# Loads from one queue with W1 ahead of x of graph 1, and a new order of operations at both ends of a two-layer graph network

## The diff under test

All loads come from SyncE. W is loaded whole ahead of adj of graph 1, and W1 ahead of x of graph 1, of gamma, beta and b. The instructions written out before the loop (first graphs) and after it (last graphs) stand in another order on all engines; among other things T0(0) on TensorE now follows the sum of W1's squares, Y1b(0) precedes Y1a(0), and T0(1) follows Y0(0). The steps of the loop are unchanged, but for one wait taken from do_inv that applied outside of the loop only. Numbers in brackets are graphs; NG is 128. The diff, cut to its core:

```diff
@@ -306,13 +306,13 @@
 
             load_adj(0)
             load_x(0)
-            load_weight(0, raw_w0, W, range(2, KI))
+            load_weight(0, raw_w0, W, range(KI))
             load_adj(1)
+            load_weight(1, raw_w1, W1T, range(KI))
             load_x(1)
             for col, src in ((gam, gamma), (bet, beta)):
                 sp.dma_start(col[:, :], src).then_inc(s_small, 16)
             load_row(b_all, b, s_b)
-            load_weight(1, raw_w1, W1T, range(KI))
             load_adj(2)
             load_x(2)
             load_weight(2, raw_w2, W2T, range(KH))
@@ -323,15 +323,15 @@
 
             next_adj(4)
             next_x(4)
+            next_x(5)
             next_adj(5)
             next_adj(6)
-            next_x(5)
             store(0)
             next_adj(7)
             next_x(6)
             next_adj(8)
+            next_x(7)
             store(1)
-            next_x(7)
             store(2)
             next_adj(9)
 
@@ -395,9 +395,11 @@
                              first=(s_wh[1], s_wl[1]) if at_step(i, g, 0) else None).then_inc(s_y1[0], 1)
 
             def do_Y1b(g, i=0):
+                pe.wait_ge(s_t1h, upto(i, g))
                 pe.wait_ge(s_t1l, upto(i, g))
                 wait(pe, s_x1, i, g + 1)
-                with_weights(Y1[1][:, :], t1h, t1l, w1h, w1l, KI, slice(CH, 2 * CH)).then_inc(s_y1[1], 1)
+                with_weights(Y1[1][:, :], t1h, t1l, w1h, w1l, KI, slice(CH, 2 * CH),
+                             first=(s_wh[1], s_wl[1]) if at_step(i, g, 0) else None).then_inc(s_y1[1], 1)
 
             def do_ROW(g, i=0):
                 m = g % 2
@@ -491,39 +493,39 @@
                 do_Y1a(b_, i)
                 do_AT(f, i)
 
-            do_AT(0); do_AT(1); do_DEG(0); do_ROW(0)
+            do_AT(0); do_DEG(0); do_P(0); do_AT(1)
             weight_sum(0, slice(0, KI))
-            do_P(0); do_T0(0); do_AT(2)
+            do_ROW(0); do_DEG(1); do_P(1); do_AT(2)
             weight_sum(1, slice(KI, 2 * KI))
+            do_T0(0)
             beta_row(range(0, 2))
-            do_Y0(0); do_T0(1); do_ROW(1); do_DEG(1)
+            do_ROW(1); do_Y0(0)
             beta_row(range(2, 4))
-            do_AT(3); do_P(1)
-            beta_row(range(4, 8)).then_inc(s_vps, 1)
-            do_ROW(2); do_T1(0)
+            do_T0(1)
+            beta_row(range(4, 6))
+            do_AT(3); do_ROW(2)
+            beta_row(range(6, 8)).then_inc(s_vps, 1)
             weight_sum(2, slice(2 * KI, 2 * KI + KH))
-            do_Y0(1); do_Y1a(0); do_Y1b(0); do_T0(2); do_AT(4); do_Y0(2); do_T1(1); do_T2(0); do_DEG(2)
-            do_Y1a(1); do_P(2); do_Y1b(1); do_T0(3); do_Y2(0); do_Y0(3); do_T1(2); do_ROW(3); do_DEG(3)
-            do_AT(5); do_T2(1); do_P(3); do_Y1a(2); do_ROW(4); do_Y1b(2); do_T0(4); do_Y2(1); do_T1(3)
-            do_DEG(4); do_Y0(4); do_T2(2); do_P(4); do_AT(6); do_Y1a(3); do_Y1b(3); do_AT(7); do_T0(5)
-            do_ROW(5); do_Y2(2); do_T1(4); do_Y0(5); do_DEG(5); do_T2(3); do_P(5); do_Y1a(4); do_AT(8)
+            do_Y0(1); do_T1(0); do_DEG(2); do_Y1b(0); do_Y1a(0); do_T0(2); do_AT(4); do_Y0(2); do_T1(1)
+            do_P(2); do_T2(0); do_Y1a(1); do_Y1b(1); do_T0(3); do_Y2(0); do_Y0(3); do_DEG(3); do_T1(2)
+            do_AT(5); do_P(3); do_ROW(3); do_T2(1); do_Y1a(2); do_Y1b(2); do_T0(4); do_ROW(4); do_Y2(1)
+            do_AT(6); do_DEG(4); do_T1(3); do_P(4); do_Y0(4); do_T2(2); do_Y1a(3); do_Y1b(3); do_T0(5)
+            do_AT(7); do_ROW(5); do_Y2(2); do_DEG(5); do_T1(4); do_Y0(5); do_P(5); do_T2(3); do_Y1a(4)
+            do_AT(8)
             steady(ENG.PE, step)
-            do_Y1b(NG - 6); do_ROW(NG - 4); do_T0(NG - 4); do_Y2(NG - 7); do_T1(NG - 5); do_DEG(NG - 4)
-            do_Y0(NG - 4); do_T2(NG - 6); do_P(NG - 4); do_Y1a(NG - 5); do_ROW(NG - 3); do_Y1b(NG - 5)
-            do_T0(NG - 3); do_Y2(NG - 6); do_T1(NG - 4); do_AT(NG - 1); do_DEG(NG - 3); do_Y0(NG - 3)
-            do_Y1a(NG - 4); do_P(NG - 3); do_T2(NG - 5); do_Y1b(NG - 4); do_ROW(NG - 2); do_T0(NG - 2)
-            do_Y2(NG - 5); do_T1(NG - 3); do_Y0(NG - 2); do_T2(NG - 4); do_DEG(NG - 2); do_Y1a(NG - 3)
-            do_P(NG - 2); do_Y1b(NG - 3); do_T0(NG - 1); do_ROW(NG - 1); do_Y2(NG - 4); do_T1(NG - 2)
-            do_Y0(NG - 1); do_Y1a(NG - 2); do_T2(NG - 3); do_Y1b(NG - 2); do_DEG(NG - 1); do_P(NG - 1)
+            do_Y1b(NG - 6); do_ROW(NG - 4); do_T0(NG - 4); do_Y2(NG - 7); do_T1(NG - 5); do_Y0(NG - 4)
+            do_Y1a(NG - 5); do_T2(NG - 6); do_DEG(NG - 4); do_Y1b(NG - 5); do_T0(NG - 3); do_P(NG - 4)
+            do_ROW(NG - 3); do_Y2(NG - 6); do_T1(NG - 4); do_Y0(NG - 3); do_Y1a(NG - 4); do_DEG(NG - 3)
+            do_T2(NG - 5); do_P(NG - 3); do_Y1b(NG - 4); do_T0(NG - 2); do_AT(NG - 1); do_ROW(NG - 2)
+            do_Y2(NG - 5); do_T1(NG - 3); do_DEG(NG - 2); do_Y0(NG - 2); do_Y1a(NG - 3); do_T2(NG - 4)
+            do_Y1b(NG - 3); do_P(NG - 2); do_ROW(NG - 1); do_T0(NG - 1); do_Y2(NG - 4); do_T1(NG - 2)
+            do_Y0(NG - 1); do_T2(NG - 3); do_Y1a(NG - 2); do_Y1b(NG - 2); do_DEG(NG - 1); do_P(NG - 1)
             do_Y2(NG - 3); do_T1(NG - 1); do_T2(NG - 2); do_Y1a(NG - 1); do_Y1b(NG - 1); do_Y2(NG - 2)
             do_T2(NG - 1); do_Y2(NG - 1)
...
         @block.scalar
         def _(act):
-            for j in range(2):
-                act.dma_start(raw_w0[:, j, :], W[j * 128:(j + 1) * 128, :]).then_inc(s_raw_w[0][j], 16)
-
             def square_sum(n, raw, unused, blocks):
...
 
             do_rsum(0); do_A_hi(0)
-            square_sum(0, raw_w0, w0h, range(0, 4))
-            do_rsum(1); do_h0_hi(0); do_P_hi(0); do_A_hi(1); do_h0(0)
+            square_sum(0, raw_w0, w0h, range(0, 1))
+            do_P_hi(0)
+            square_sum(0, raw_w0, w0h, range(1, 4))
+            do_h0_hi(0); do_A_hi(1); do_h0(0)
             square_sum(1, raw_w1, w1h, range(0, 1))
+            do_rsum(1)
             split_hi(0, raw_w0, w0h, range(0, 1))
-            square_sum(1, raw_w1, w1h, range(1, 2))
+            square_sum(1, raw_w1, w1h, range(1, 3))
+            do_P_hi(1)
+            square_sum(1, raw_w1, w1h, range(3, 4))
+            split_hi(0, raw_w0, w0h, range(1, 2))
+            do_rsum(2)
+            split_hi(0, raw_w0, w0h, range(2, 3))
             do_t0h(0)
-            square_sum(1, raw_w1, w1h, range(2, 4))
-            split_hi(0, raw_w0, w0h, range(1, 3))
+            split_hi(0, raw_w0, w0h, range(3, 4))
             square_sum(2, raw_w2, w2h, range(0, 1))
-            split_hi(0, raw_w0, w0h, range(3, 4))
-            do_h0_hi(1); do_h0(1)
+            do_h0_hi(1)
             split_hi(1, raw_w1, w1h, range(0, 1))
             square_sum(2, raw_w2, w2h, range(1, 2))
-            split_hi(1, raw_w1, w1h, range(1, 2))
-            do_rsum(2); do_t0h(1)
+            do_h0(1)
             square_sum(2, raw_w2, w2h, range(2, 3))
             do_A_hi(2)
-            split_hi(1, raw_w1, w1h, range(2, 3))
             square_sum(2, raw_w2, w2h, range(3, 4))
-            do_xh(0)
-            square_sum(2, raw_w2, w2h, range(4, 5))
-            do_xh_hi(0)
-            square_sum(2, raw_w2, w2h, range(5, 8))
-            do_rsum(3); do_P_hi(1); do_t1h(0)
-            split_hi(1, raw_w1, w1h, range(3, 4))
-            do_vq(0)
-            split_hi(2, raw_w2, w2h, range(0, 2))
-            do_rsum(4); do_h0_hi(2)
-            split_hi(2, raw_w2, w2h, range(2, 3))
-            do_h0(2); do_rsum(5)
-            split_hi(2, raw_w2, w2h, range(3, 4))
-            do_ha(0); do_A_hi(3); do_hb(0); do_t0h(2)
+            split_hi(1, raw_w1, w1h, range(1, 2))
+            square_sum(2, raw_w2, w2h, range(4, 7))
+            do_t0h(1)
+            square_sum(2, raw_w2, w2h, range(7, 8))
+            do_xh(0); do_xh_hi(0)
+            split_hi(1, raw_w1, w1h, range(2, 4))
+            do_t1h(0)
...
 
             def do_inv(g, i=0):
                 dve.wait_ge(s_cm, upto(i, g))
-                wait_apart(dve, s_hbl, i, g - 1)
                 dve.reciprocal(inv_t[:, :], cm[:, :]).then_inc(s_bi, 1)
 
             def do_HB_hi(g, i=0):
...
-            do_HT(0); do_ahat(0); do_bn0(0); do_A_lo(0); do_dds(0); do_aggr0(0); do_cm(0); do_w_hi(0)
-            do_u0(0); do_w_lo(0); do_inv(0); do_HB_hi(0); do_ahat(1); do_HB_lo(0); do_HT(1)
+            do_dds(0); do_HT(0); do_cm(0); do_ahat(0); do_inv(0); do_w_hi(0); do_bn0(0); do_HB_hi(0)
+            do_w_lo(0); do_aggr0(0); do_HB_lo(0); do_dm(0); do_A_lo(0); do_u0(0); do_ahat(1); do_P_lo(0)
             weight_magnitude(0)
-            do_w_hi(1); do_cm(1); do_bn0(1)
+            do_w_hi(1); do_HT(1)
             weight_scale(0)
-            do_s_in(0); do_dds(1); do_h0_lo(0); do_dm(0)
+            do_ri(0); do_h0_lo(0); do_dds(1); do_dn(0); do_w_lo(1); do_A_lo(1); do_cm(1); do_inv(1)
+            do_HB_hi(1); do_HB_lo(1)
+            split_lo(0, raw_w0, w0h, w0l, range(0, 1))
+            do_bn0(1)
             widen_beta()
-            do_aggr0(1); do_base0(0)
-            split_lo(0, raw_w0, w0h, w0l, range(0, 1))
```

(161 more changed lines are left out.)

59 lines of the change are left out of this document (removed).

## What the kernel has to compute

```python
# layer 0, for each graph
h = relu(layernorm(x))
A_hat = A + I
d = A_hat.sum(-1) ** -0.5
x = x + (A_hat * d[:, None] * d[None, :]) @ (h @ W + b)
# layer 1, for each graph; H = (adj != 0), w = first row of adj
h = relu(layernorm(x))
def conv(v, W, b):                       # hypergraph convolution
    m = (1 / H.sum(0))[:, None] * (H.T @ (v @ W.T))
    return (1 / (H @ w))[:, None] * (H @ m) + b
z = relu(conv(h, W1, b1))
z = layernorm(z) * gamma + beta
x = x + h + conv(z, W2, b2)      # conv's residual is its own input h
```

## Where the time went without the edit

| what | value |
|---|---|
| time, median of 3 runs | 2095.6 us (2089.36 to 2096.3) |
| profiled execution | 2091.09 us, span 2089.0 us |
| TensorE (PE) busy | 2055.6 us, 98% |
| VectorE (DVE) busy | 1811.2 us, 87% |
| ScalarE (ACT) busy | 1138.6 us, 55% |
| GpSimd (POOL) busy | 1348.8 us, 65% |

### Profiler output for the unedited kernel

One profiled execution on the slowest core, in us unless ns is written; L12 is line 12 of the kernel. 1 busy time (PEld: TensorE's weight loads), 2 busy tenths in 40 slices (PEclk: granted clock), 3 DMA queues, 4 the chain that ended last, 5 costly groups with the idle time before them and its releaser, 6 DMA issues. The chain is left out here.

```text
span 2089.0 us, 52725 instructions
## 1 busy us (share of the span) xinstructions
PE 2055.6 (98%) x14614; PEld 1141.2 (55%) x14614; DVE 1811.2 (87%) x4642; ACT 1138.6 (55%) x2097; POOL 1348.8 (65%) x2190
## 2 busy tenths in 40 slices
...
DMA packets 58344, 82.11 MB, mean 39 GB/s; under 512 B 6736, under 2 KB 23120, under 8 KB 58320
## 3 DMA queue, kind: packets, MB, share of 16 engines
...
## 5 line engine op out<-in xcount | busy, mean ns | idle before, releaser
L749 DVE SCALAR_TENSOR_TENSOR z<-ps_c,dn,b_all 128x512 f32<-128x512 f32 x256 | 189.9, 742 | 157.3 <-PE ps_c L370 157.3
L629 ACT ACTIVATE hn_hi<-h,nm,sc 128x1024 f16<-128x1024 f32 x128 | 158.9, 1241 | 232.9 <-POOL nm L1245 232.8
L1137 POOL TENSOR_TENSOR rd<-u,neg_half 128x2 f32<-128x2 f32 x128 | 137.5, 1074 | 199.3 <-DVE u L823 199.2
L1232 POOL TENSOR_SCALAR u<-st 128x1 f32<-128x1 f32 x128 | 89.6, 700 | 273.4 <-DVE st L949 273.2
L610 ACT ACTIVATE P_hi<-ps_p 128x128 f16<-128x128 f32 x128 | 35.3, 276 | 418.9 <-PE ps_t L361 408.8
L556 ACT ACTIVATE h<-z 128x512 f32<-128x512 f32 x256 | 161.0, 629 | 188.0 <-DVE z L749 180.0
L370 PE MATMUL ps_c<-w1h,t1l 128*128 128x512 f16 x1024 | 262.8, 379 | 0.0
L1196 POOL TENSOR_TENSOR scr<-x1b,xh 128x512 f32<-128x512 f32 x128 | 262.7, 2052 | 0.1
L370 PE MATMUL ps_c<-w1l,t1h 128*128 128x512 f16 x1024 | 262.8, 379 | 0.0
L370 PE MATMUL ps_c<-w1h,t1h 128*128 128x512 f16 x1024 | 262.4, 378 | 0.2 <-DVE t1l L929 0.2
L370 PE MATMUL ps_y<-w2h,t2h 128*128 128x512 f16 x1024 | 241.9, 379 | 2.4 <-issue 2.4
...
## 6 DMA issues: line engine op xcount, KB each, us to landing
out_dram<-out_t SPq DMA_DIRECT2D x128, 256.0 KB, 2.0
...
```

The source lines that it names most:

```text
L629: act.activation(hn_hi[:, :], h[:, :], ACT.Identity, bias=nm2[:, m:m + 1], scale=sc2[:, m:m + 1])\
L749: dve.scalar_tensor_tensor(out=z[:, cols], in0=Y1[n][:, :], scalar=dn1[:, m:m + 1], in1=b1_all[:, cols], op0=ALU.mult, op1=ALU.add).then_i ...
```

## Forecast, written ahead of the run

The prediction took TensorE to bound the kernel, with only its holes before and after the loop to win: 0.5 + 1.8 + 0.7 + 1.0 = 4.0 us, so 2095.6 - 4.0 = 2091.6 us, range 2084 to 2098.

## Measured

The kernel needs nearly the same time, 0.34% less.

| | before | changed |
|---|---|---|
| median of 8 runs | 2093.52 us (2089.36 to 2096.53) | 2086.27 us (2083.83 to 2088.75) |
| ratio, 95% interval | | 0.9966 [0.9954, 0.9977] |
| profiled execution | 2091.09 us | 2088.66 us |
| its span | 2089.0 us | 2086.9 us |
| TensorE busy | 2055.6 us | 2057.0 us |

The change made the kernel 0.34% faster, between 0.23 and 0.46%. The two profiled executions differ by only 2.4 us, the medians by 7.25 us; the runs of both kernels scatter over 5 to 7 us, and where that comes from is part of what follows. One more thing did change in the loop: on TensorE, Y1b got a second wait, for t1h. It costs nothing that can be seen: between 200 and 1980 us TensorE has no idle time in either trace.

The account below looks back on a forecast made before the run.

Parts of the forecast that it names:

- Up to the first Y0: Kernel's start: W1 issued earlier shortens ScalarE's 1.96 us wait, W0 slightly later takes part back; 0.5 us gained by Y0(0).
- From there to Y0 of the third graph: Between Y0(0) and Y0(2): VectorE's earlier h0_lo of graph 2 wins back half of 3.6 us of TensorE idle time, 1.8 us.
- The two holes that were counted: TensorE idle after Y0(0): 1.65 us for h0_lo of graph 2 and 1.95 us before Y0(2); half expected back.
- The 0.7 us forecast from the clock: Around Y0(2), four matmuls took 1.79 us in a stretch with granted clock 0.84; 0.7 us expected back.
- The head's 3.0 us forecast: Before the loop: 0.5 us by Y0(0), 1.8 us from holes before Y0(2) and 0.7 us from the clock.
- Tail: Behind the loop: two 30 us stretches with 1.35 and 1.84 us of TensorE idle time; 1.0 of 3.2 us counted as gain.
- the last chain: Last graph's Y1b, normalisation, T2 and Y2: same order as before, so no gain.
- The way to slower that was named: T0(0) behind W1's sum delays Y0(0) by 2 us, new orders open 5 us of VectorE holes: 2102 us; slower 0.13.

## Afterwards

### Why the time came out at 2086.27 us

The forecast was a small gain, 2091.6 us with a range of 2084 to 2098 us, and "within 0.3%" as the likeliest outcome. The direction was right and the time lies in the range, which was wide because it took in the scatter of the runs. But the forecast gain of 4.0 us was little more than half of the 7.25 us measured, the measured 0.34% is just outside the likeliest outcome (its interval, 0.23 to 0.46%, lies on both sides of 0.3%), and the time was not won where the forecast had it.

**The main cause is the new order of the operations at the two ends, not the loads.** With the new orders and the old loads the kernel took 2086.41 us, ratio 0.9968 [0.9956, 0.9981], as with the whole change (0.9966). With the new loads and the old orders it took 2093.71 us, ratio 1.001 [0.9999, 1.002]. The new tail alone gives 0.9982 [0.9971, 0.9992] and the new head alone 0.9989 [0.9978, 0.9999].

In some executions TensorE stands still for 2 to 3.5 us right behind the loop (told of below); what the change adds up to is best read from two traces without this. Between the first trace of the kernel before (2091.09 us) and the trace with the new orders and the old loads (2085.46 us) the spans differ by 5.3 us: 3.2 us up to ROW(NG-4), a group of small matmuls just behind the loop, 2.5 us from there to the last Y2 (the last product of the last graph), 1.3 us in the last store, less 1.7 us that the last Y2 took longer.

**Up to the first Y0: 0.5 us forecast, not told apart from zero.** The forecast had W1 arrive earlier but W a little later. It missed the first load of all: with ScalarE's two loads of W issued at the same 0.73 us, the transpose of adj of graph 0 started at 3.26 to 3.70 us in four traces, and without them at 2.57 to 2.61 us in four. But little of that arrives. The first Y0 went from 22.19 to 21.00 us in the two traces of the result, but stood at 21.06 us in another execution of the unchanged kernel and at 21.28 us with the new tail alone, and at 21.66 and 20.88 us in the two other traces with the new loads and the new head. The means are 21.5 and 21.2 us, nearer to each other than the traces of one head are. In the old order the new loads do harm: T0(0) started at 15.87 us instead of 11.27 us, and the first Y0 at 24.66 us, since VectorE took the statistics of x of graph 1 first, which then landed behind W1.

**From there to Y0 of the third graph: 1.8 us of holes forecast, none in the traces.** This is the step of the head that failed. The two holes that were counted did shrink, from 1.65 and 1.95 us to 0.99 and 1.34 us, 1.27 us less (the wait for h0_lo is gone, and one for z is left in its place). But Y1b(0) now waits 2.49 us for t1l. In all, TensorE stood idle 5.12 us between its first Y0 and Y0(2) before the change and 5.17 us after it. The 0.7 us forecast from the clock is a matter of chance: in all four traces with the old head the clock fell in the head (0.84 or 0.83 over 10 us), with the new one it fell in two of four, among them the changed kernel's (0.83; four matmuls of Y0(2) took 1.87 us, before 1.79 us). Where it did not fall, the twelve matmuls of Y0(2) took 2.6 us instead of 4.2 us. What decides it no run here shows.

**What the head did give came later, in waits that the forecast did not name.** In the timeline of TensorE before the change:

```profile
53.23 1.02 PE L370 MATMUL ps_c<-w1h,t1h 128*128 128x512 f16 x4 [0.16 <-DVE t1l L929]
64.81 1.02 PE L370 MATMUL ps_c<-w0h,t0h 128*128 128x512 f16 x4 [0.26 <-issue]
91.53 0.22 PE L359 MATMUL ps_c<-A_hi,h_hi 128*128 128x128 f16 x1 [0.28 <-DVE h_lo L830]
108.43 0.22 PE L359 MATMUL ps_c<-A_hi,h_hi 128*128 128x128 f16 x1 [0.76 <-DVE h_lo L830]
```

and in the changed kernel one wait is left:

```profile
67.60 0.22 PE L359 MATMUL ps_t<-P_hi,hn_hi 128*128 128x128 f16 x1 [0.61 <-issue]
```

The four, 1.46 us in sum, are in all four traces with the old head (1.46 to 1.54 us); with the new head there is one of 0.61 or 0.62 us, or none. The last of them is already in the first step of the loop. ROW(NG-4) starts 2.49 us earlier, of which 0.92 us are there by Y0(2) and 1.57 us come behind it. It starts at 1986.29 to 1987.92 us in three traces with the old head and the old loads, at 1983.85 to 1985.43 us in three with the new head, 2.2 us earlier in the mean. The head's 3.0 us forecast is thus near to the truth in sum, but not in its parts, and that is luck.

**Tail: 1.0 us forecast, 2.5 us where there is no standstill.** This is the term that was most under-sized. From ROW(NG-4) to the last Y2 both traces of the result take 91.1 us, but 2.46 us of the changed kernel's are a standstill at the exit of the loop, told of below; the trace with the new orders and the old loads has no such standstill and takes 88.6 us. In the timeline of TensorE before the change:

```profile
1989.42 0.22 PE L359 MATMUL ps_c<-A_hi,h_hi 128*128 128x128 f16 x1 [1.31 <-DVE h_lo L830]
...
2000.59 0.22 PE L359 MATMUL ps_t<-P_hi,hn_hi 128*128 128x128 f16 x1 [1.84 <-issue]
```

VectorE now writes h0_lo(NG-4) ahead of what held it up before, so the wait of 1.31 us in front of T0(NG-4) is gone; and TensorE's 1.84 us in front of T2 are gone too. That second wait begins on VectorE, which in the kernel before stands 2.80 us in front of an instruction that waits for nothing, just ahead of hn, from which hn_lo is made, which T2 needs. In the timeline of VectorE before the change:

```profile
1998.04 0.18 DVE L817 BATCH_NORM_AGGREGATE st<-raw 128x2 f32<-128x6 f32 x1 [2.80 <-issue]
```

and in the changed kernel the stall is 0.87 us and falls in another place:

```profile
2000.22 0.75 DVE L865 SCALAR_TENSOR_TENSOR x<-ps_c,cx,base 128x512 f32<-128x512 f32 x1 [0.87 <-issue]
```

VectorE's stall is 2.71 to 2.86 us in the four traces with the old tail and 0.83 to 1.30 us in the four with the new one. The forecast took a third of TensorE's idle sums there without asking what ended each. That VectorE waits for a transfer of code there is likely (before the change such transfers begin at 1996 and 1998 us) but was not tested.

**The end: nothing forecast.** The forecast had the last chain gain nothing, because its order is the same. The last store landed in 2.0 us instead of 3.3 us, and the last Y2 took 7.02 us instead of 5.35 us, part of it at the lower of the clock's two levels (1.2 instead of 2.4 GHz). Neither comes with the change every time: with TensorE leaving the loop one turn earlier the last Y2 ran at full clock, and in a slower execution of the unchanged kernel it took 7.04 us.

**The runs' scatter, which the forecast took for noise.** The 5.3 us between the two traces without a standstill are close to the 5.5 us between the lowest runs (2089.36 and 2083.83 us). The medians lie 7.25 us apart because half of the 8 runs of the kernel before took 2095.6 us or more; in a later set of runs only 11 of 30 took 2093.99 us or more, and there the medians of the kernel before and of the new orders with the old loads lie only 4.4 us apart. So a part of the 7.25 us is in which runs were drawn. A trace of the unchanged kernel that took 2096.02 us shows what such a run has: TensorE stands 2.94 us in the middle of T0(NG-4), right behind the loop, the granted clock is 0.89 from 1990 to 2020 us, and the last Y2 takes 7.04 us instead of 5.35. The changed kernel can have the same standstill (2.46 us in its trace) and the slow last Y2 (7.02 us); that all of them came together in one of its 8 runs is unlikely, since the highest took 2088.75 us, but only one of the 8 was traced.

The standstill comes from the exit of the loop: with TensorE leaving the loop one turn earlier, it ended at 1955.07 us instead of 1988.32 us. In the eight traces a transfer of 0.02 MB on a queue for instructions begins at the earliest 3 us ahead of the first ROW behind the exit and at the latest 3 us behind it, and wherever TensorE stood still, it went on 2.4 to 2.8 us after the start of that transfer (1985.6 and 1988.32 us in the changed kernel; 1988.5 and 1991.34 us in the slower run of the kernel before). In the first trace of the kernel before the transfer began at 1986.3 us and T0(NG-4) at 1989.42 us, because it waited for h0_lo until then: that wait covered the transfer. With the new orders and the old loads the transfer began at 1981.9 us, 2.9 us ahead of ROW(NG-4), and TensorE did not stand still at all. That this transfer is what TensorE waits for is read from these times; no run changed the transfer alone, and the later transfers of this kind, as at 1972.6 us in the kernel that leaves its loop earlier, have no standstill beside them. So a part of what the new tail saves in front of T0(NG-4) is handed to the standstill in the executions in which the transfer comes late. The Trainium skill's page "Runtime: NRT & Kernel Launch", section "Instruction fetch mechanics", states that code is fetched in blocks of 16 KiB and that a taken branch whose target is not in the window held forces a transfer first; the trace agrees with the size (0.02 MB). Whether the exit of this loop is such a branch no run here shows; the standstill took 2.1 to 3.5 us.

Two things stay open: why that transfer begins at another time from one execution to the next, and when the clock falls behind it. With a standstill of 2.94 us after a wait of 1.47 us the clock read 0.89 over the next 30 us, with 3.47 after 1.32 us it read 0.96, with 2.13 us alone 0.96 over the 40 us around it, and with 2.46 or 2.12 us alone 1.00. With the new head and the old tail ten of twelve runs had a mean clock of 0.998 or less, and the median stayed at 2090.51 us though in its trace the tail was reached 4.1 us earlier than in that of the kernel before: from ROW(NG-4) to the last Y2 it took 94.4 us instead of 91.1, so most of that head's gain was lost there.

**The way to slower that was named,** a delay of the first Y0 by T0(0) standing behind W1's sum, did not come: T0(0) ran at 16.1 us, 4.8 us later than before, and Y0(0) still did not come later. A new hole did open, the 2.49 us in front of Y1b(0), but as much idle time closed around it. (The terms named, 2095.6 + 2 + 5, make 2102.6 us and not 2102.)
